# A graph layer with routed experts: unpadded first-pass tiles, 24 closing tiles without scatter, and finished rows scattered from the expert tiles

## The chip, the cores and the metric

The kernel runs on one core of a Trainium2 chip. The metric is the device time of one execution in microseconds (us). The engines are PE (TensorE), DVE (VectorE), ACT (ScalarE), POOL (GpSimd) and SP (SyncE); PEld is TensorE's weight load. POOL issues the indirect DMAs, SP and ACT issue the plain ones. L12 is line 12 of the kernel before.

## The reference

There are 3125 nodes with 256 features and 53125 directed edges, sorted by destination, each with 256 features. The layer is a message passing step followed by a mixture of 32 experts with top-1 routing, both residual.

```python
H = layernorm(x); raw = concat([H[idx], E, H[idx] + E, H[idx] * E])     # per edge, 1024 wide
m_fwd  = raw(idx=src) @ W_fwd.T  + b_fwd      # summed over the edges at dst
m_back = raw(idx=dst) @ W_back.T + b_back     # summed over the edges at src
agg = (segment_sum(m_fwd, dst) + segment_sum(m_back, src)) / max(count, 1)
x = x + layernorm(leaky_relu(agg) + H) * gamma + beta
xf = layernorm(x); e = argmax(xf @ router_w.T + router_b)               # one of 32 experts
out = x + relu(relu(xf @ W1[e] + b1[e]) @ W2[e] + b2[e])
```

The weights are applied after the sums: for every node the kernel needs the sum of H, of E and of H*E over its edges, once by destination and once by source, and the count.

## The kernel before, in words

Nodes are cut into 25 blocks of 128 (`NBLK`); each block has 769 sums per node for each direction in the large tensor `arena`. Edges are handled in tiles of 128, 440 tiles (`TILES`) in each of two passes, eight to a loop turn (`UNROLL`), so 55 turns (`GROUPS`). A tile belongs to one block: a one-hot matrix (edge by node of the block) times the tile's 512 columns `[H row, E row]` and 257 columns `[product, 1]` gives its sums.

**First pass, by destination.** The edges lie in order of destination, and each block's edges are padded to whole tiles. SP (`load_tiles`, L323) loads a tile's six words per edge (`to_table`, keys and indices) and its edge rows. POOL (`first_pass`, L498) gathers the H rows by source (`gather`, L483) and, three tiles later, scatters the edge rows with their key into a second table ordered by source (`send`, L489; `rows_by_src`, called `from_dram`). ACT (`keyed`, L601) turns a key into a one-hot matrix with five activations that wait for one another (L607, L610, L613, L595, L598), in a ring of four. DVE forms the product (`product`, L886), adds the tile's sums to the block (L920), and for every two tiles works out the scatter's target rows (L893 to L899): an edge that lies outside the tile's block gets a row beyond the table, and the scatter leaves it out. TensorE runs the matmuls (L1202, L1203). A tile's buffer is loaded again when its matmul is done and its scatter has landed (semaphores `mm_done`, `sent`).

**Second pass, by source.** SP loads whole tiles of the scattered table (L357). It begins when all scatters have landed (L352, 353). POOL gathers H rows by destination. The rest is as above, without scatter.

**Tables.** They are built ahead of the passes by DVE, TensorE and ACT: where each block's tiles begin, which block a tile belongs to (`tile_blk_i`), the first edge and node of a tile (`first_e`, `first_n`), and the table rows that SP loads (`tile_rows_i`). If the edges turn out unsorted (`flag_i`), a slower branch is taken.

**Blocks.** 25 turns transpose the sums, apply the weights, and make x1 (the row after the first residual) and its normalized row xn in `arena`, in columns 0:256 and 256:512 of the block. TensorE and DVE find each node's expert and its slot in a table ordered by expert, each expert padded to whole tiles (56 tiles, `FT`).

**Experts.** ACT had filled that table (`rows_by_expert`, `xs_dram`) with padding by one DMA during the first pass (L626), after the weights were turned. POOL scatters the xn rows into it, 25 indirect DMAs (L533). SP loads four tiles at a time into two buffers (`load_rows`, L400). For a tile, TensorE transposes the rows (`rows_T`, L1281), ACT copies them out (L678), TensorE applies the first layer (L1298), ACT the bias and relu (L684), TensorE the second layer (L1306), DVE the relu into `y2` (`results`, L1108). After four tiles SP writes `y2` to `outputs_by_expert` (L412), and DVE waits for that (`ys_out`) before it writes `y2` again. When all is written, POOL gathers the outputs by slot, 25 indirect DMAs (L543), DVE adds x1 (L1130) and SP writes the output (L417).

## Time and profile before

| | us |
|---|---|
| median of 3 runs (2280.32 to 2282.66) | 2282.55 |
| the profiled execution | 2279.39 |
| its span, first to last instruction | 2277.5 |
| PE busy | 1669.1 (73%) |
| DVE busy | 1508.5 (66%) |
| POOL busy | 1374.9 (60%) |
| ACT busy | 1178.4 (52%) |

The mean granted clock of TensorE is 0.875 of full speed. The shares are averages over stages with different limits. The chain that ended last gives PE 29%, "issue" (time in which an engine waits for nothing that the profile shows) 24%, POOL 21% and DMA 12%. A row of the timeline holds the start, the duration, engine and line, what is written from what, and in brackets the idle time ahead of it with what ended it.

### The profile page before, as it was taken

To read this page: it belongs to the slowest core of one execution; us is meant where nothing else is said; L and a number is where in the kernel's file an instruction comes from. 1 tells how busy PE (TensorE), PEld (TensorE's weight loads), DVE (VectorE), ACT (ScalarE), POOL (GpSimd) and SP (SyncE) were. 2 spreads that over 40 slices of the span, in tenths; PEclk is the share of its full clock that TensorE was granted. 3 is DMA by queue.
4 is the path that set the end of the run, shared out by engine and by line. 5 is a ranking of instruction groups with operands and counts; after the bars stand their busy time and mean duration, and the time that the engine had idled before them with its cause. 6 is when DMAs were issued, how large, how long until landed. Compare 5 with 4: busy or idle time off the path is not lost.

```text
span 2277.5 us, 38849 instructions
## 1 busy us (share of the span) xinstructions
PE 1669.1 (73%) x5336; PEld 983.0 (43%) x5336; DVE 1508.5 (66%) x3241; ACT 1178.4 (52%) x3433; POOL 1374.9 (60%) x1437
## 2 busy tenths in 40 slices
PE   5566666666676666666765999999999978882681
PEld 1233333333333333323332555555555557771571
DVE  6464655665666556555655899999999957775132
ACT  6456566655665666656665455555555534330240
POOL 3376777777777777777777777777777710002204
PEclk6688788888887888889888999999999999996795
DMA  5557555555555555555554666676667721150344
GB/s 184 187 150 253 150 152 153 149 151 150 150 152 149 154 152 151 152 153 153 150 153 118 190 203 196 204 202 200 204 199 204 193 53 33 32 99 26 120 149 134
DMA packets 299054, 347.70 MB, mean 153 GB/s; under 512 B 113321, under 2 KB 252787, under 8 KB 297745
## 3 DMA queue, kind: packets, MB, share of 16 engines
q1 hardware_dynamic: 231224, 158.05, 25.8%
q0 software_dynamic: 66144, 176.68, 25.4%
q10 hardware_dynamic: 1654, 12.64, 1.4%
q8 instruction: 10, 0.16, 0.0%
q14 instruction: 22, 0.18, 0.0%
HBM read 260.17 MB, written 90.28 MB: 154 GB/s over the span
## 4 chain that ended last, share of the span: by engine, by line
PE 29%; issue 24%; POOL 21%; DMA 12%; DVE 9%; DVEq 1%; POOLq 1%; SPq 1%; ACT 0%; ACTq 0%
PE ps L1202 16%; POOL X L485 11%; POOL rows_by_src L494 8%; PE ps L1203 8%; DMA X<-h_rows,X 4%; DMA rows_by_src<-X,slot_to 2%; DMA outputs_by_expert<-X 2%; DMA X<-to_table 2%; PE ps L1227 1%; POOL rows_by_expert L533 1%; POOL X L543 1%; PE ps L1298 1%; DVE X L983 1%; DMA arena<-in_dst_dram 1%; DVE arena L934 1%
## 5 line engine op out<-in xcount | busy, mean ns | idle before, releaser
L1202 PE MATMUL ps<-X,PROH 128*128 128x512 f32 x1760 | 1024.5, 666 | 423.4 <-DVE PROH L905 422.5
L485 POOL DMA_INDIRECT X<-h_rows,X x880 | 844.5, 960 | 344.7 <-issue 222.6
L920 DVE TENSOR_TENSOR arena<-arena,ps 128x769 f32 x880 | 835.5, 949 | 30.0 <-PE ps L1203 28.2
L598 ACT ACTIVATE PROH<-dist,ones_m 128x128 f32<-128x128 f32 x880 | 353.4, 402 | 602.1 <-PE ps L1203 570.3
L905 DVE TENSOR_TENSOR PROH<-X 128x256 f32<-128x256 f32 x880 | 376.6, 428 | 412.8 <-DMA X<-h_rows,X 303.9
L1202 PEld LDWEIGHTS ps<-X,PROH 128*128 128x128 f32 x1760 | 346.9, 209 | 560.6 <-DVE PROH L905 513.8
L1203 PEld LDWEIGHTS ps<-PROH 128*128 128x128 f32 x1760 | 362.4, 206 | 483.1 <-issue 483.1
L1203 PE MATMUL ps<-PROH 128*128 128x257 f32 x1760 | 563.8, 404 | 0.0
L494 POOL DMA_INDIRECT rows_by_src<-X,slot_to x440 | 444.1, 1009 | 149.1 <-issue 126.8
L595 ACT ACTIVATE dist<-iota_f,key_blk 128x128 f32<-128x128 f32 x440 | 176.7, 401 | 14.3
L595 ACT ACTIVATE dist<-iota_f,X 128x128 f32<-128x128 f32 x440 | 170.7, 388 | 11.6 <-DMA X<-rows_by_src 11.6
L613 ACT ACTIVATE key_blk<-key_dst,first_n 128x1 f32<-128x1 f32 x440 | 129.6, 295 | 53.9
L1227 PE MATMUL ps<-w_gnn,X 128*128 128x256 f32 x600 | 140.4, 384 | 0.0
L607 ACT ACTIVATE late<-X,first_e 128x1 f32<-128x1 int32 x440 | 123.8, 281 | 29.3 <-DMA X<-to_table 22.1
L527 POOL TENSOR_TENSOR arena<-arena,X 128x256 f32 x25 | 17.7, 708 | 198.9 <-DMA arena<-in_x_dram 198.9
L610 ACT ACTIVATE key_dst<-late,X 128x1 f32<-128x1 f32 x440 | 129.6, 295 | 14.4
L1227 PEld LDWEIGHTS ps<-w_gnn,X 128*128 128x128 f32 x600 | 110.5, 191 | 13.6 <-DVE X L979 0.5
L543 POOL DMA_INDIRECT X<-outputs_by_expert,rows x25 | 25.2, 1010 | 120.0 <-DMA outputs_by_expert<-X 112.7
L1112 DVE TENSOR_SCALAR X<-ps 128x256 f32<-128x256 f32 x56 | 23.7, 423 | 102.2 <-PE ps L1306 61.4
L678 ACT ACTIVATE X<-ps 128x256 f32<-128x256 f32 x56 | 21.5, 383 | 86.5 <-PE ps L1287 86.5
L893 DVE SCALAR_TENSOR_TENSOR outside<-key_blk 128x2 f32<-128x2 f32 x220 | 34.3, 156 | 37.1 <-ACT key_blk L613 29.4
L533 POOL DMA_INDIRECT rows_by_expert<-arena,rows x25 | 25.8, 1034 | 49.9 <-DVEq L1079 42.6
(212 smaller groups left out, 979.4 us busy)
## 6 DMA issues: line engine op xcount, KB each, us to landing
X<-rows_by_src SPq DMA_DIRECT2D x440, 129.0 KB
X<-in_edge_attr_dram SPq DMA_DIRECT2D x440, 128.0 KB, 2.3
X<-h_rows,X POOLq DMA_INDIRECT x880, 2.9
rows_by_expert<-w_gnn ACTq DMA_DIRECT2D x1, 7168.0 KB, 24.1
X<-rows_by_expert SPq DMA_DIRECT2D x14, 512.0 KB, 3.9
outputs_by_expert<-X SPq DMA_DIRECT2D x14, 512.0 KB, 3.1
X<-to_table SPq DMA_DIRECT2D x440, 3.0 KB
rows_by_src<-X,slot_to POOLq DMA_INDIRECT x440
```

The source lines that it names most:

```text
L485: g.indirect_dma_start(out=Xv[:, u, at_:at_ + D], out_offset=None, in_=table_rows[:, :], in_offset=bass.IndirectOffsetOnAxis(ap=Xi[:, u, 2 ...
L494: g.indirect_dma_start(out=from_dram[:, :], out_offset=bass.IndirectOffsetOnAxis(ap=slot_to[:, u:u + 1], axis=0), in_=Xv[:, u, D:D + SENT] ...
L595: a.activation(dist[:, (u % 2) * P:(u % 2 + 1) * P], iota_f[:, :], ACT.Square, bias=key).then_inc(dist_ready, 1)
L598: a.activation(OHv[:, u % RING, :], dist[:, (u % 2) * P:(u % 2 + 1) * P], ACT.Relu, scale=-1.0, bias=ones_m[:, 0:1]).then_inc(oh_ready, 1)
L607: a.activation(late[:, w:w + 1], Xi[:, u, 2 * D + EDGE:2 * D + EDGE + 1], ACT.Relu, scale=-1.0, bias=first_e[:, bass.ds(n, 1)]).then_inc(l ...
L610: a.activation(key_dst[:, w:w + 1], late[:, w:w + 1], ACT.Identity, scale=4096.0, bias=Xv[:, u, 2 * D + NDST:2 * D + NDST + 1]).then_inc(k ...
L613: a.activation(key_blk[:, u:u + 1], key_dst[:, w:w + 1], ACT.Identity, bias=first_n[:, bass.ds(n, 1)]).then_inc(key_done, 1)
L905: v.tensor_tensor(PRv[:, u % RING, 0:D], Xv[:, u, 0:D], Xv[:, u, D:2 * D], ALU.mult).then_inc(prod_ready, 1)
L920: v.tensor_tensor(sums, sums, ps[u % RING][:, 0:SW], ALU.add).then_inc(summed, 1)
L1202: nc.tensor.matmul(acc[:, 0:512], OHv[:, u % RING, :], Xv[:, u, 0:2 * D], start=True, stop=True)
L1203: nc.tensor.matmul(acc[:, 512:SW], OHv[:, u % RING, :], PRv[:, u % RING, :], start=True, stop=True).then_inc(mm_done, 1)
L1227: last = nc.tensor.matmul(ps[2][:, 0:D], ST[:, d, kk, :], w_gnn[:, (d * 6 + kk) * D:(d * 6 + kk + 1) * D], start=(d == 0 and kk == 0), sto ...
```

## The change

The first pass keeps 440 tiles, but its first 416 (`MAIN`) are simply 128 edges each in order, without padding; every edge of them is scattered. Such a tile is added to one block; a tile that holds the border between two blocks is computed once more for the next block. These are the last 24 tiles, and they are not scattered. Where a block's border falls on a tile's border, the extra tile matches no edge (`FAR`). The tables follow: the block of a tile, its first edge, and the test for the scatter, which now leaves out only what lies before all (8192 in place of 127.5). The unsorted branch stays as it was.

At the end, the table by expert holds 513 words a row: x1, xn and the node's number; the padding's number is beyond the output. The fill comes from a small row, prepared by POOL. The table is loaded into four buffers in `arena`. DVE forms relu(second layer) + x1 in one operation into one of eight buffers, and POOL scatters the 128 rows by the node's number into the output, 56 indirect DMAs; numbers beyond the output are left out. A buffer is loaded again when the scatters of its four tiles have landed. `outputs_by_expert`, its writing and gathering, the last additions and the last writes are gone.

```diff
+XR = 2 * D + 1
+XB = 4
+MAIN = -(-E // P)
+FAR = 65536.0
...
-        xs_dram = dram("rows_by_expert", (FT * P, D))
-        ys_dram = dram("outputs_by_expert", (FT * P, D))
+        xs_dram = dram("rows_by_expert", (FT * P, XR))
...
                         sp.wait_ge(mm_done, k * UNROLL + u + 1)
-                        if not isinstance(k, int):
+                        if sends is not None:
+                            sp.wait_ge(sent[u], 16 * sends)
+                        elif not isinstance(k, int):
                             sp.wait_ge(sent[u], k16)
...
                 load_tiles(0, True)
-                with sp.Fori(1, GROUPS) as k:
+                with sp.Fori(1, MAIN // UNROLL) as k:
                     load_tiles(k, True)
+                with sp.Fori(MAIN // UNROLL, GROUPS) as k:
+                    load_tiles(k, True, MAIN // UNROLL)
+                for u in range(UNROLL):
+                    sp.wait_ge(sent[u], 16 * (MAIN // UNROLL))
...
             def load_rows(k):
-                if k >= 2:
-                    sp.wait_ge(f_xT, ES * (k - 1))
-                sp.dma_start(xt2[k % 2], xs_dram[k * ES * P:(k + 1) * ES * P, :].rearrange("(s p) d -> p s d", p=P)
-                             ).then_inc(xt_in[k % 2], 16)
...
+                if k >= XB:
+                    for t in range((k - XB) * ES, (k - XB + 1) * ES):
+                        sp.wait_ge(out_done[t % YG], 16 * (t // YG + 1))
+                sp.dma_start(xt2[k % XB], xs_dram[k * ES * P:(k + 1) * ES * P, :].rearrange("(s p) d -> p s d", p=P)
+                             ).then_inc(xt_in[k % XB], 16)
...
+            g.memset(pad_row[:, 0:XR - 1], 0.0).then_inc(pad_ready, 1)
+            g.memset(pad_row[:, XR - 1:XR].bitcast(I32), 1 << 20).then_inc(pad_ready, 1)
...
+            def rests_of_blocks():
+                with g.Fori(16 * (MAIN // UNROLL + 1), 16 * GROUPS + 1, 16) as loads:
+                    for u in range(UNROLL):
+                        g.wait_ge(const_ready, CONSTS)
+                        g.wait_ge(meta_in[u], loads)
+                        gather(u, SRC, h_dram, 0, got[u])
+
             with g.If(sorted_reg == 1):
-                first_pass(False)
+                first_pass(False, MAIN // UNROLL)
+                rests_of_blocks()
...
+            g.wait_ge(x1_done, NBLK)
+            g.iota(node_id, pattern=[[P, NBLK]], base=0, channel_multiplier=1).then_inc(ids_ready, 1)
...
-                    in_=S0[0:n, b, D:2 * D], in_offset=None).then_inc(xs_out, 16)
+                    in_=S0[0:n, b, 0:XR], in_offset=None).then_inc(xs_out, 16)
...
+            for t in range(FT):
+                g.wait_ge(f_oc, t + 1)
                 g.indirect_dma_start(
...
+                    out=out[:, :], out_offset=bass.IndirectOffsetOnAxis(
+                        ap=xt2[t // ES % XB][:, t % ES, XR - 1:XR].bitcast(I32), axis=0),
+                    in_=yg[:, t % YG, :], in_offset=None, bounds_check=N - 1, oob_is_err=False).then_inc(out_done[t % YG], 16)
...
-            a.wait_ge(wt_read, 6)
-            a.dma_start(xs_dram.rearrange("(p g a) w -> p g (a w)", p=P, a=8),
-                        w_gnn[:, 0:8 * D].rearrange("p (g w) -> p g w", g=1).broadcast_to([P, FT // 8, 8 * D])
+            a.wait_ge(pad_ready, 2)
+            a.dma_start(xs_dram.rearrange("(p g) w -> p g w", p=P),
+                        pad_row.rearrange("p (g w) -> p g w", g=1).broadcast_to([P, FT, XR])
                         ).then_inc(xs_init, 16)
...
-            done(v.tensor_scalar(past[0:B, :], tile_n[0:B, :], at_part[0:B, TO:TO + 1], None, ALU.is_ge))
...
-                    v.scalar_tensor_tensor(outside[:, :], key_blk[:, u:u + 2], P - 0.5, key_blk[:, u:u + 2],
+                    v.scalar_tensor_tensor(outside[:, :], key_blk[:, u:u + 2], 8192.0, key_blk[:, u:u + 2],
...
-                if t % ES == 0 and t:
-                    v.wait_ge(ys_out, 16 * (t // ES))
+                if t >= YG:
+                    v.wait_ge(out_done[t % YG], 16 * (t // YG))
                 v.wait_ge(f_o, t + 1)
-                v.tensor_scalar(y2[:, t % ES, :], f_o_ps[t % 3], 0.0, None, ALU.max).then_inc(f_oc, 1)
+                v.scalar_tensor_tensor(yg[:, t % YG, :], f_o_ps[t % 3], 0.0, xt2[t // ES % XB][:, t % ES, 0:D],
+                                       ALU.max, ALU.add).then_inc(f_oc, 1)
...
-                v.tensor_tensor(y, y, S0[0:n, b, 0:D], ALU.add).then_inc(out_ready, 1)
```

On POOL, the end of the first pass's loop for sorted edges and what follows it, before (L485 a gather of H rows, L494 a scatter of edge rows, L499 the loop's end; the loop runs 55 times):

```order
L485 DMA X<-h_rows,X 128x256 [waits meta_in7,const_ready]
L494 DMA rows_by_src<-X,slot_to 56320x258 [waits slot_known4,edges_in4,const_ready]
L494 DMA rows_by_src<-X,slot_to 56320x258 [waits slot_known4,edges_in5,const_ready]
L494 DMA rows_by_src<-X,slot_to 56320x258 [waits slot_known6,edges_in6,const_ready]
L494 DMA rows_by_src<-X,slot_to 56320x258 [waits slot_known6,edges_in7,const_ready]
L499 REGISTER_ALU
L499 COMPARE_AND_BRANCH
L511 UNCONDITIONAL_BRANCH
```

The same place in the changed kernel (L487 the gather, L496 the scatter; the first loop runs 52 times, the second, L514, three times):

```order
L496 DMA rows_by_src<-X,slot_to 56320x258 [waits slot_known6,edges_in6,const_ready]
L496 DMA rows_by_src<-X,slot_to 56320x258 [waits slot_known6,edges_in7,const_ready]
L501 REGISTER_ALU
L501 COMPARE_AND_BRANCH
L514 UNCONDITIONAL_BRANCH
L487 DMA X<-h_rows,X 128x256 [waits meta_in0,const_ready]
L487 DMA X<-h_rows,X 128x256 [waits meta_in1,const_ready]
L487 DMA X<-h_rows,X 128x256 [waits meta_in2,const_ready]
L487 DMA X<-h_rows,X 128x256 [waits meta_in3,const_ready]
L487 DMA X<-h_rows,X 128x256 [waits meta_in4,const_ready]
```

A second loop of eight gathers stands behind the first, with no scatter between them.

On POOL, the end of the program before (L533 the scatter into the table by expert, L543 the gather of outputs; 25 of each):

```order
L533 DMA rows_by_expert<-arena,rows 7168x256 [waits slots_x_ready,xs_init]
L533 DMA rows_by_expert<-arena,rows 7168x256 x24
L543 DMA X<-outputs_by_expert,rows 128x256 [waits ys_out]
L543 DMA X<-outputs_by_expert,rows 128x256 x7
L543 DMA X<-outputs_by_expert,rows 128x256 [waits out_done0]
```

And in the changed kernel:

```order
L540 IOTA arena 128x25 [waits x1_done]
L546 DMA rows_by_expert<-arena,rows 7168x513 [waits slots_x_ready,xs_init,ids_ready]
L546 DMA rows_by_expert<-arena,rows 7168x513 x24
L553 DMA out_dram<-X,arena 3125x256 [waits f_oc] x56
L56 UNCONDITIONAL_BRANCH
```

The gathers behind the expert stage are replaced by scatters that each wait for one tile's result (`f_oc`), so POOL works during the stage.

On SP, the loads of the table by expert before (L403) with the writes of outputs between them (L412):

```order
L403 DMA X<-rows_by_expert 128x4x256 [waits xs_out]
L403 DMA X<-rows_by_expert 128x4x256
L403 DMA X<-rows_by_expert 128x4x256 [waits f_xT]
L412 DMA outputs_by_expert<-X 128x4x256 [waits f_oc]
L403 DMA X<-rows_by_expert 128x4x256 [waits f_xT]
```

And in the changed kernel:

```order
L413 DMA arena<-rows_by_expert 128x4x513 [waits xs_out]
L413 DMA arena<-rows_by_expert 128x4x513 x3
L413 DMA arena<-rows_by_expert 128x4x513 [waits out_done2,out_done3,out_done1,out_done0]
L413 DMA arena<-rows_by_expert 128x4x513 [waits out_done6,out_done7,out_done5,out_done4]
L413 DMA arena<-rows_by_expert 128x4x513 [waits out_done2,out_done3,out_done1,out_done0]
```

The loads are twice as wide, four stand ahead of the first wait, and the wait is for landed scatters in place of transpositions.

## Rows read from the trace of the kernel before

**Rows 1.** Stages: length, PE, PEld, DVE, ACT, POOL busy, clock, DMA share, GB/s.

```profile
90.00:1244.50 1154.50, 761.03 (x1832) 386.28 (x1832) 682.27 (x1545) 705.16 (x2206) 868.55 (x880) 0.85 0.53 155
...
1253.00:1830.00 577.00, 570.76 (x1744) 328.22 (x1744) 544.77 (x869) 303.61 (x871) 416.11 (x437) 1.00 0.69 198
...
190.00:200.00 10.00, 6.54 (x18) 3.18 (x17) 6.00 (x14) 6.30 (x20) 7.56 (x8) 0.93 1.02 395
...
2131.00:2232.70 101.70, 84.04 (x560) 76.98 (x560) 32.42 (x109) 41.66 (x112) 0.00 (x0) 0.94 0.42 132
```

**Rows 2.** Groups by line, POOL: busy us, mean ns | idle before.

```profile
L485 POOL DMA_INDIRECT X<-h_rows,X x880 | 844.5, 960 | 344.7 <-issue 222.6
...
L494 POOL DMA_INDIRECT rows_by_src<-X,slot_to x440 | 444.1, 1009 | 149.1 <-issue 126.8
```

**Rows 3.** Timeline of POOL, last groups of the first pass and first gather of the second.

```profile
1182.87 0.99 POOL L485 DMA_INDIRECT X<-h_rows,X  x1 [0.30 <-issue]
...
1203.52 0.99 POOL L485 DMA_INDIRECT X<-h_rows,X  x1 [0.30 <-issue]
...
1243.49 0.98 POOL L494 DMA_INDIRECT rows_by_src<-X,slot_to  x1 [0.30 <-issue]
...
1248.91 0.99 POOL L485 DMA_INDIRECT X<-h_rows,X  x1 [4.43 <-DMA X<-rows_by_src]
```

**Rows 4.** Timeline of ACT, first activation of two successive tiles of the first pass.

```profile
1233.33 0.28 ACT L607 ACTIVATE late<-X,first_e 128x1 f32<-128x1 int32 x1
...
1235.18 0.28 ACT L607 ACTIVATE late<-X,first_e 128x1 f32<-128x1 int32 x1
```

**Rows 5.** Timeline of PE, last tile of the first pass and first of the second.

```profile
1242.56 0.59 PE L1203 MATMUL ps<-PROH 128*128 128x257 f32 x2
...
1252.88 2.08 PE L1202 MATMUL ps<-X,PROH 128*128 128x512 f32 x2 [9.73 <-DVE PROH L905]
```

**Rows 6.** DMA issues by line: count, KB each, median us to landing.

```profile
X<-in_edge_attr_dram SPq DMA_DIRECT2D x440, 128.0 KB, 2.3
...
rows_by_expert<-w_gnn ACTq DMA_DIRECT2D x1, 7168.0 KB, 24.1
...
X<-rows_by_expert SPq DMA_DIRECT2D x14, 512.0 KB, 3.9
```

**Rows 7.** Timeline of ACT after the fill of the table by expert was issued.

```profile
203.97 0.29 ACT L607 ACTIVATE late<-X,first_e 128x1 f32<-128x1 int32 x1 [6.55 <-DMA X<-to_table]
```

**Rows 8.** Timeline of all engines, start of the expert stage.

```profile
2121.61 1.56 POOL L533 DMA_INDIRECT rows_by_expert<-arena,rows  x1 [0.30 <-issue]
...
2127.21 10.50 SPq L403 DMA_DIRECT2D X<-rows_by_expert  x3
...
2131.13 2.08 PE L1287 MATMUL ps<-ident,X 128*128 128x128 f32 x8 [18.10 <-DMA X<-rows_by_expert]
...
2136.71 0.42 DVE L1112 TENSOR_SCALAR X<-ps 128x256 f32<-128x256 f32 x1 [39.00 <-PE ps L1306]
...
2138.04 0.61 PE L1287 MATMUL ps<-ident,X 128*128 128x128 f32 x4
...
2139.37 0.61 PE L1287 MATMUL ps<-ident,X 128*128 128x128 f32 x4
...
2144.50 0.42 DVE L1112 TENSOR_SCALAR X<-ps 128x256 f32<-128x256 f32 x1 [3.01 <-DMA outputs_by_expert<-X]
```

**Rows 9.** Timeline of PE late in the expert stage, transpositions of two successive tiles.

```profile
2215.46 1.02 PE L1287 MATMUL ps<-ident,X 128*128 128x128 f32 x4
...
2217.99 1.05 PE L1287 MATMUL ps<-ident,X 128*128 128x128 f32 x4
```

**Rows 10.** Timeline of DVE and POOL, end of the program.

```profile
2232.24 0.42 DVE L1112 TENSOR_SCALAR X<-ps 128x256 f32<-128x256 f32 x1 [0.58 <-PE ps L1306]
...
2235.84 0.99 POOL L543 DMA_INDIRECT X<-outputs_by_expert,rows  x1 [112.67 <-DMA outputs_by_expert<-X]
...
2272.66 0.42 DVE L1130 TENSOR_TENSOR X<-X,arena 53x256 f32<-53x256 f32 x1 [2.95 <-DMA X<-outputs_by_expert,rows]
```

More of the change, by code:

```diff
@@ L140, in gnn_ffn @@
         delta_t = carve(TILES)
-        past = carve(TILES)
+        assert MAIN % UNROLL == 0 and TILES - MAIN == NBLK - 1
         past_h = carve(2 * TILES, BF16)
         at_part = carve(4)
-        jump = carve(P)
         own = carve(3 * NBLK)
@@ L196, in gnn_ffn @@
         b1T = rows[0:NH, 360:360 + NX]
+        pad_row = rows[:, 0:XR]
+        node_id = S0[:, :, 2 * D].bitcast(I32)
         ps = [ctx.enter_context(nc.psum_tensor(f"ps{i}", [P, 1024], F32)) for i in range(4)]
@@ L350, in _ @@
                     load_tiles(k, False)
-            for u in range(UNROLL):
-                sp.wait_ge(sent[u], 16 * GROUPS)
+                for u in range(UNROLL):
+                    sp.wait_ge(sent[u], 16 * GROUPS)
             with sp.Fori(GROUPS, 2 * GROUPS) as k:
@@ L361, in _ @@
             sp.wait_ge(loop_done, 1)
+            sp.wait_ge(xs_init, 16)
             for r, v in ((bf_r, b_fwd), (bb_r, b_back), (ga_r, gamma), (be_r, beta), (rb_r, router_b)):
@@ L496, in send, with first_pass @@
                     in_=Xv[:, u, D:D + SENT], in_offset=None, bounds_check=SLOTS - 1, oob_is_err=False).then_inc(sent[u], 16)
-            def first_pass(gather_edges):
-                with g.Fori(16, 16 * GROUPS + 1, 16) as loads:
+            def first_pass(gather_edges, groups):
+                with g.Fori(16, 16 * groups + 1, 16) as loads:
                     for u in range(UNROLL):
@@ L810, in _ @@
             B = NBLK - 1
+            upto, ends_at, at_tile = sm(8, NBLK), sm(9, NBLK), sm(3, NBLK)
+            done(v.tensor_tensor_scan(upto, ones_m[:, 0:NBLK], tot_ps[TO], 0.0, ALU.mult, ALU.add))
+            done(v.tensor_scalar(sm(5, dt=I32)[:, 0:NBLK], upto, float(P - 1), None, ALU.add))
+            done(v.tensor_scalar(sm(6, dt=I32)[:, 0:NBLK], sm(5, dt=I32)[:, 0:NBLK], 7, None, ALU.logical_shift_right))
+            done(v.tensor_copy(ends_at, sm(6, dt=I32)[:, 0:NBLK]))
+            to_end = tend[0:B, TO * NBLK:TO * NBLK + B]
@@ L815, in _ @@
+            done(v.scalar_tensor_tensor(at_tile[0:B, 0:B], at_tile[0:B, 0:B], in_order[0:B, :], to_end, ALU.mult, ALU.add))
+            done(v.tensor_tensor(own[0:B, 2 * B:3 * B], at_tile[0:B, 0:B], eye, ALU.mult))
             done(v.tensor_reduce(at_part[0:B, 0:3], own[0:B, 0:3 * B].rearrange("p (f b) -> p f b", f=3), AX.X, ALU.add))
-            done(v.tensor_scalar(past[0:B, :], tile_n[0:B, :], at_part[0:B, TO:TO + 1], None, ALU.is_ge))
-            for d in (TO, FROM):
-                done(v.tensor_scalar(past_h[0:B, d * TILES:(d + 1) * TILES], tile_n[0:B, :], at_part[0:B, d:d + 1], None,
-                                     ALU.is_ge))
@@ L820, in _ @@
-            v.tensor_scalar(jump[0:B, :], ones_m[0:B, :], at_part[0:B, 2:3], None, ALU.mult).then_inc(past_ready, 1)
+            for d, t0, t1, f in ((TO, 0, MAIN, TO), (TO, MAIN, TILES, 2), (FROM, 0, TILES, FROM)):
+                ins = v.tensor_scalar(past_h[0:B, d * TILES + t0:d * TILES + t1], tile_n[0:B, t0:t1], at_part[0:B, f:f + 1],
+                                      None, ALU.is_ge)
+                if d == TO:
+                    done(ins)
+                else:
+                    ins.then_inc(past_ready, 1)
@@ L1124, in _ @@
                     results(t - 2)
-            for b in range(NBLK):
-                n = P if b < NBLK - 1 else TAIL
-                v.wait_ge(y_in[b % YG], 16 * (b // YG + 1))
-                y = yg[0:n, b % YG, :]
-                v.tensor_tensor(y, y, S0[0:n, b, 0:D], ALU.add).then_inc(out_ready, 1)
         @block.tensor
@@ L1157, in _ @@
             B = NBLK - 1
-            nc.tensor.matmul(delta_ps, jump[0:B, :], past[0:B, :], start=True, stop=True)
             for d in (TO, FROM):
@@ L1311, in _ @@
             for i in range(6):
-                nc.tensor.matmul(f_o_ps[i % 3], ident[:, :], arena[:, 0:D], start=True, stop=True)
+                nc.tensor.matmul(f_o_ps[i % 3], ident[:, :], w_gnn[:, 0:D], start=True, stop=True)
             rows_T(0)
```

73 lines of the change are left out of this document (29 added, 44 removed).

## Prediction

> **What bounds the kernel now.** I read the busy table by stage first, then one engine at a time in the stages that the diff touches. The first pass runs from 90 to 1244.5 us, the second from 1253 to 1830, the expert layers from 2131 to 2232.7 [rows 1]; what follows up to 2277.5 is the gather of the finished rows and their writing.
>
> In the first pass no compute engine is full (PE 761 of 1154.5 us, DVE 682, ACT 705), and POOL shows 868.5 us of work [rows 1]. The reader is to see in POOL's own rows that it is full all the same: each indirect DMA keeps it 0.96 us (gather) or 1.01 us (scatter) [rows 2], 0.30 us of issue lies ahead of each, and nothing else does [rows 3]. A group of eight tiles takes 1203.52 - 1182.87 = 20.65 us for 16 such DMAs, 2.58 us a tile [rows 3]. **POOL's issue rate sets the first pass.**
>
> Between the passes there is a hole. POOL's last scatter starts at 1243.49, its next gather waits 4.43 us for a load of the scattered rows [rows 3], and TensorE goes from its last tile at 1242.56 to 1252.88 with nothing, and starts again slowly: 2.08 us for the pair of 512-column matmuls [rows 5]. In the second pass a tile takes 577 / 437 = 1.32 us (POOL's count is the tiles), with PE at 570.8 of 577 us and the clock at 1.00 [rows 1].
>
> In the expert stage 56 tiles take 101.7 us, 1.82 each, although two successive tiles start their transpositions 1.33 us apart (2138.04, 2139.37) [rows 8]. The difference is the one output buffer of four tiles: VectorE sits 3.01 us until the write to DRAM has landed [rows 8]. Then comes a tail on POOL: the last result at 2232.24, the first gather of outputs at 2235.84, the last addition at 2272.66, the end at 2277.5 [rows 10].
>
> **First pass.** Edges are loaded by SP directly [rows 6], so the branch for sorted edges is taken and the 24 scatterless tiles exist. Until then nothing changes in POOL's work per tile, so its 52nd group ends where it ended: 1182.87 is the start of the third group from the end, after 416 tiles. From there to the first matmul of the second pass the kernel before needs 1252.88 - 1182.87 = 70.0 us: 62 us of tiles and the hole.
>
> Now POOL has 24 gathers only, 1.26 us each with issue. What is late next is ScalarE: its five activations on a padded key follow one another, 1235.18 - 1233.33 = 1.85 us a tile [rows 4], while PE and DVE could go near the second pass's 1.32. ScalarE enters with four one-hot matrices in its ring, a lead of 4 x (1.85 - 1.32) = 2.1 us. So 24 x 1.85 - 2.1 = 42.3 us, after 4 us from the first gather to its matmul (1248.91 to 1252.88) [rows 3, 5]. The hole shuts, because all scatters have landed some 40 us before the second pass's loads; I leave 2.5 us for VectorE, which prepares no product across the loop's end. First matmul of the second pass: 1182.87 + 4 + 42.3 + 2.5 = 1231.7, **21.2 us earlier**, and TensorE comes in warm, which saves about half of the 2.08 us [rows 5], 1.0. Together **22.2 us**. Bounds: at 1.32 us a tile 33 us would be saved; if VectorE's key steps and slow spells of TensorE push the tile to 2.2 us, 12 (52.8 us in place of 42.3). I take the value at ScalarE's row because nothing in the change shortens that chain.
>
> Setup: three more small operations on VectorE ahead of the rank products, and one of 24x440 fewer: +0.2 us. The larger table work behind them is hidden by the write of the edge table, and the two fills of the pad row by POOL's wait for the first load.
>
> **The fill of the expert table.** It grows from 7.17 MB to 14.7 MB, and its descriptors shrink from 8 KB to 2 KB. Before, the fill landed in 24.1 us [rows 6]; in its middle the engines were full (share 1.02, 395 GB/s) [rows 1], and ScalarE waited 6.55 us for a key load [rows 7]. Most of that hid behind POOL's backlog; I put the loss at some 3.5 us. At the same rate the fill now takes 49 us, at half of it 98. Bounds for the change: nothing or a small gain (-3.5), if the pass gets its 155 GB/s beside it, and +22, if the pass runs at a bit over half its speed for 49 us. I take **+4.5**, nearer the known stall than the far end. The Trainium skill (DMA: Bandwidth & Descriptors, Queues, rings and completion order) says that each DMA engine goes round between its queues a packet at a time. By that smaller packets would leave the loads a larger share, and the sum would be some 8 us lower; no row here shows a fill of 2 KB rows, so I stay with the bounds.
>
> **Expert stage.** The scatter into the table keeps its 25 DMAs; each row has twice the bytes. The last one, at 2121.61, is followed by SP's first load at 2127.21 and the first transposition at 2131.13 [rows 8]. A load is now 1.05 MB instead of 0.52, whose median landing was 3.9 us [rows 6]; between no more and twice as much I take +1.9, and +1 for the wider scatter: first transposition at 2134.0, first result 5.6 us behind it as now (2131.13 to 2136.71) [rows 8], at 2139.6.
>
> Then three engines meet. PE needs 1.33 us a tile [rows 8]; POOL's new scatter into the output 1.01 + 0.30 = 1.31 [rows 2, 3]; VectorE one 0.42 us operation as before. The write to DRAM that stopped VectorE is gone. What is late next is the window of 16 tiles: a load waits until four scatters have landed. Scatter about 4 us, load 5.8, two tiles of lead and the chain to a result about 4.5: 14.3 us, against 13 tiles x 1.33 = 17.3 that pass before the loaded tile is due. It fits with 3 us to spare. With 1.34 us a tile the last result starts at 2139.6 + 55 x 1.34 = 2213.3. Behind it are 0.42 us, the last scatter (1.0, and up to 4.6 until it has landed, as from 2121.61 to 2127.21 [rows 8]) and the end: about 2219. **58.4 us** less than 2277.5, of which 20 come from the cadence and the rest from the tail, whose 25 gathers, additions and writes are gone.
>
> **Sum.** -22.2 + 0.2 + 4.5 - 58.4 = -75.9. The profiled execution took 2279.39 us (span 2277.5), so 2203.5; the median of the runs lies 3.2 us higher, and I say **2204**.
>
> **Rivals.**
> (a) The fill hurts: +22 instead of +4.5, 2221. For: the load that came 6.55 us late [rows 7], twice the bytes. Against: the pass needs little over half of the DMA engines (share 0.53) [rows 1]. 0.20.
> (b) Loads set the expert stage: rows of 2052 bytes, 14.7 MB. If each load takes twice the 3.9 us and they follow one another, 14 x 7.8 = 109 us instead of 75: 2238. Against: at 395 GB/s [rows 1] the whole is 37 us. 0.07. The Trainium skill (DMA: Bandwidth & Descriptors, How a descriptor splits into AXI transactions) says that a descriptor starting off a 256-byte boundary also fetches the bytes before it; worked out from it, 2052-byte rows cost on average some 8% more, an estimate, which speaks for (b) but not for a doubling.
> (c) The scatterless tiles run at 1.32 us: ScalarE's lead is used better than I think. 33 instead of 22.2: 2193. 0.12.
> (d) TensorE is granted half its clock in the expert stage: from 2215.46 to 2217.99 a tile took 2.53 us there [rows 9], against 1.34. For all 56 tiles +67: 2271. Against: with POOL at 1.31 and PE at 1.33 PE hardly pauses. 0.05.
> (e) Slower than before: the window becomes the clock of the expert stage. A load waits for scatters, the scatters for results, the results for the load; if the round of 16 tiles takes longer than 16 x 1.34 = 21.4 us, all three engines idle. It makes the kernel slower from 16 x (1.34 + 75.9/56) = 43 us a round on; at 48, 3.0 us a tile, 2297. Against: its pieces add up to a third of that [rows 6, 8]. 0.02.
> (f) The change doesn't do what it says: were the edges unsorted to the kernel, all 440 tiles would scatter and only the expert stage would gain: 2226. Against: SP's 440 edge loads [rows 6]. 0.01.
>
> **How the numbers follow.** The forecast has 0.53. Range 2184 to 2238: down to (c) with a fill that costs nothing, up to (a) with some of (b); left out are (d), (e) and rare sums, under 0.2. A measurement of this kernel tells about 0.2%, 4.6 us, from no change. All but (e) are faster by more: faster 0.97, same 0.01, slower 0.02.
>
> **What would show it.** Right: POOL's group of eight stays at 20.65 us up to the 52nd, then gathers alone; ScalarE without idle in the 24 tiles, 1.85 us apart; TensorE without a hole before the second pass. In the expert stage transpositions 1.33 us apart throughout, VectorE never waiting for a scatter, 56 scatters with about 1.3 us between starts, and an end some 5 us behind the last result. Wrong: a first pass that lags before its 52nd group ends (the fill), TensorE waiting for a load every fourth tile (b), tiles 2.5 us apart at a clock of 0.5 (d), SP's loads far behind the scatters they wait for (e).

## The result and the profile after

The changed kernel takes 2264.22 us (median of 4 runs, 2263.12 to 2266.19) beside 2282.35 us for the kernel before in the same comparison: a ratio of 0.9925, interval 0.9911 to 0.9939. It is faster, by 18 us where 78 were forecast, and its time lies outside the range of 2184 to 2238. The profiled execution took 2263.97 us, with a span of 2262.2.

The spans can be cut at four events that both traces show: the start of POOL's 53rd group in the first pass, the last scatter into the table by expert, the first transposition of the expert stage, and the end.

| stretch | before, us | after, us | difference | predicted |
|---|---|---|---|---|
| start to POOL's 53rd group (setup, and the fill) | 1182.87 | 1226.16 | **+43.3** | +4.7 |
| to the last scatter into the table (24 tiles, second pass, blocks) | 938.7 | 918.1 | -20.7 | -22.2 |
| to the first transposition (scatter lands, first load) | 9.5 | 27.5 | **+18.0** | +2.9 |
| to the end (56 tiles and what follows) | 146.4 | 90.5 | -55.9 | -61.3 |
| sum | 2277.5 | 2262.2 | -15.3 | -75.9 |

The two large misses are both in transfers that write the wider rows of the table by expert. The DMA issues of the changed kernel, with KB each and median us to landing (of before: [rows 6]):

```profile
rows_by_expert<-rows ACTq DMA_DIRECT2D x1, 14364.0 KB, 106.6
arena<-rows_by_expert SPq DMA_DIRECT2D x14, 1026.0 KB, 6.2
...
out_dram<-X,arena POOLq DMA_INDIRECT x56, 3.9
rows_by_expert<-arena,rows POOLq DMA_INDIRECT x25, 17.2
```

The fill has twice the bytes and takes 4.4 times as long (24.1 before). The stages of the changed kernel while it lies in the queues, and while the scatter into the table lands (length, busy time of PE, PEld, DVE, ACT, POOL, then clock, DMA share, GB/s):

```profile
181.00:211.00 30.00, 15.55 (x32) 8.20 (x32) 12.04 (x28) 13.69 (x44) 11.92 (x12) 0.72 1.02 208
211.00:285.00 74.00, 33.74 (x58) 13.96 (x59) 23.35 (x54) 27.29 (x82) 32.02 (x33) 0.68 1.08 222
2112.00:2145.00 33.00, 5.46 (x12) 3.82 (x12) 6.33 (x13) 0.00 (x0) 25.17 (x25) 0.55 0.93 119
2145.00:2166.00 21.00, 0.00 (x0) 0.00 (x0) 0.00 (x0) 0.00 (x0) 0.78 (x1) 0.50 0.74 119
```

The reader is to see the two last columns side by side. In [rows 1] the engines were full (1.02) at 395 GB/s; here they are as full and move 208 to 222. From 2112 on, with no transfer but the scatter in progress, they are busy 0.93 and 0.74 of the time at 119 GB/s. They are busy without moving much: slow packets, not many bytes.

POOL's timeline during the fill and at the beginning of the 24 last tiles:

```profile
211.18 0.99 POOL L487 DMA_INDIRECT X<-h_rows,X  x1 [3.73 <-DMA X<-to_table]
...
219.14 0.94 POOL L487 DMA_INDIRECT X<-h_rows,X  x1 [4.15 <-DMA X<-to_table]
...
247.16 0.99 POOL L487 DMA_INDIRECT X<-h_rows,X  x1 [1.13 <-DMA X<-to_table]
...
284.74 0.99 POOL L487 DMA_INDIRECT X<-h_rows,X  x1 [1.49 <-DMA X<-to_table]
...
309.54 0.99 POOL L487 DMA_INDIRECT X<-h_rows,X  x1 [0.31 <-issue]
...
1224.87 0.98 POOL L496 DMA_INDIRECT rows_by_src<-X,slot_to  x1 [0.30 <-issue]
1226.16 0.98 POOL L487 DMA_INDIRECT X<-h_rows,X  x1 [0.30 <-issue]
```

POOL waits for the key loads ahead of nearly every gather; the groups from 211.18 and from 247.16 take 36.0 and 37.6 us in place of 20.65 [rows 3]. By 309.54 the delay is nearly complete (41.5 us behind the same group before, at 268.04), and POOL, which sets this pass, never makes it up.

The 24 tiles and the border between the passes, on ACT and PE (beside [rows 4, 5]):

```profile
1250.35 0.28 ACT L618 ACTIVATE late<-X,first_e 128x1 f32<-128x1 int32 x1
...
1252.21 0.28 ACT L618 ACTIVATE late<-X,first_e 128x1 f32<-128x1 int32 x1
```

```profile
1270.87 1.02 PE L1219 MATMUL ps<-X,PROH 128*128 128x512 f32 x2
...
1274.21 1.12 PE L1219 MATMUL ps<-X,PROH 128*128 128x512 f32 x2 [1.88 <-DVE PROH L928]
1275.17 0.83 PE L1220 MATMUL ps<-PROH 128*128 128x257 f32 x2
1275.80 1.91 PE L1219 MATMUL ps<-X,PROH 128*128 128x512 f32 x2
```

ACT's tiles are 1.86 us apart. The pass ends at 1274.21, where PE waits 1.88 us for VectorE's first product of the new pass; that is 48.05 us after the first of the 24 gathers, where 70.0 were needed before and 48.8 forecast.

The expert stage (beside [rows 8, 10]):

```profile
2144.23 1.56 POOL L546 DMA_INDIRECT rows_by_expert<-arena,rows  x1 [0.30 <-issue]
2165.97 19.03 SPq L413 DMA_DIRECT2D arena<-rows_by_expert  x5
2171.72 2.07 PE L1304 MATMUL ps<-ident,arena 128*128 128x128 f32 x8 [36.18 <-DMA arena<-rows_by_expert]
...
2178.12 0.61 PE L1304 MATMUL ps<-ident,arena 128*128 128x128 f32 x4
2178.26 1.02 POOL L553 DMA_INDIRECT out_dram<-X,arena  x1 [32.48 <-DVE X L1135]
...
2179.45 0.61 PE L1304 MATMUL ps<-ident,arena 128*128 128x128 f32 x4
...
2253.72 0.98 POOL L553 DMA_INDIRECT out_dram<-X,arena  x1 [0.30 <-issue]
```

From the last scatter to the first load there are 21.7 us (5.6 before, 6.6 forecast). Behind the load the stage does what was said: 5.75 us to the first transposition, tiles 1.33 us apart, no wait of VectorE for a write. The 56 scatters take 75.5 us from the first start to the last, 1.37 each, and 8.5 us follow.

### The profile page after: what moved, and what is told of

It is laid out like the page before. It is cut to its first block, busy times and chain, and to the rows that moved or that the text cites. A ratio compares the mean times of both kernels' runs of the same rounds, so it can differ in the third digit from the quotient of the medians.

```text
span 2262.2 us, 38864 instructions
## 1 busy us (share of the span) xinstructions
PE 1676.0 (74%) x5334; PEld 978.3 (43%) x5334; DVE 1496.5 (66%) x3222; ACT 1180.1 (52%) x3433; POOL 1386.4 (61%) x1447
## 4 chain that ended last, share of the span: by engine, by line
PE 29%; issue 22%; POOL 19%; DMA 16%; DVE 9%; ACT 1%; DVEq 1%; POOLq 1%; SPq 1%; ACTq 0%
PE ps L1219 16%; POOL X L487 10%; PE ps L1220 8%; POOL rows_by_src L496 7%; DMA rows_by_src<-X,slot_to 4%; DMA X<-to_table 4%; DMA X<-h_rows,X 4%; PE ps L1244 1%; POOL rows_by_expert L546 1%; DMA rows_by_expert<-arena,rows 1%; DVE X L1006 1%; DMA arena<-rows_by_expert 1%; DMA X<-rows_by_src 1%; DMA arena<-in_dst_dram 1%; DVE arena L957 1%
## 5 line engine op out<-in xcount | busy, mean ns | idle before, releaser
L487 POOL DMA_INDIRECT X<-h_rows,X x880 | 848.4, 964 | 387.5 <-issue 219.0
L496 POOL DMA_INDIRECT rows_by_src<-X,slot_to x416 | 420.9, 1012 | 145.0 <-issue 120.1
L553 POOL DMA_INDIRECT out_dram<-X,arena x56 | 55.1, 984 | 53.8 <-DVE X L1135 38.3
L1135 DVE SCALAR_TENSOR_TENSOR X<-ps,arena 128x256 f32<-128x256 f32 x56 | 23.8, 425 | 91.3 <-PE ps L1323 91.1
L689 ACT ACTIVATE X<-ps 128x256 f32<-128x256 f32 x56 | 21.5, 384 | 103.9 <-PE ps L1304 103.6
L1304 PE MATMUL ps<-ident,arena 128*128 128x128 f32 x224 | 35.9, 285 | 37.1 <-DMA arena<-rows_by_expert 37.1
```

What stands on the lines that cost most here:

```text
L487: g.indirect_dma_start(out=Xv[:, u, at_:at_ + D], out_offset=None, in_=table_rows[:, :], in_offset=bass.IndirectOffsetOnAxis(ap=Xi[:, u, 2 ...
L496: g.indirect_dma_start(out=from_dram[:, :], out_offset=bass.IndirectOffsetOnAxis(ap=slot_to[:, u:u + 1], axis=0), in_=Xv[:, u, D:D + SENT] ...
```

## The experiments

**The two halves alone.** The first kernel is the kernel before with the first pass of the change only; the second has the expert stage and its table only.

```diff
 e1, beside the changed kernel
-            a.dma_start(xs_dram.rearrange("(p g) w -> p g w", p=P), pad_row...
+            a.dma_start(xs_dram.rearrange("(p g a) w -> p g (a w)", p=P, a=8), w_gnn[:, 0:8 * D]...
-                    in_=S0[0:n, b, 0:XR], in_offset=None).then_inc(xs_out, 16)
+                    in_=S0[0:n, b, D:2 * D], in_offset=None).then_inc(xs_out, 16)
...
 e2, beside the changed kernel
-                first_pass(False, MAIN // UNROLL)
-                rests_of_blocks()
+                first_pass(False)
```

> The unpadded first pass with its 24 scatterless tiles alone; table, fill and expert stage as in the kernel before. If the two parts add up and the fill of the wide table is what took the gain, the first pass gains its 22 us here: 2282 - 22 = 2260 us, and the loss at the fill is no longer there (group 53 of the first pass starts at about 1183 us, as before). Rival, that the 22 us were an artefact of a pass that was already late: 2275 to 2282.

> The wide table, its fill and the direct scatter into the output alone; the first pass as before. If the parts add up: 2264 + 22 = 2286 us, so slower than the kernel before by about 4 us, with POOL losing some 43 us to the fill. Rival, that fill and scatterless tiles only hurt together: 2225 to 2240.

Measured: 2257.35 us (ratio 0.9902, interval 0.9885 to 0.992) and 2284.72 us (1.002, 1.0008 to 1.0031), beside 2280.36. So the first pass, priced at 22 us, brings 23, and the expert stage with its table, priced at a gain of 54, costs 4; the two add up to what the whole change brings. Its own trace has the fill landing after 101.0 us and the scatter after 16.3.

**The fill behind the passes.** The fill of 2052-byte rows is taken out of the first pass and issued by ScalarE after the first turn of the blocks.

```diff
-            a.dma_start(xs_dram..., pad_row...).then_inc(xs_init, 16)      # first pass
             for i in range(DEPTH):
                 turn(i)
+                if i == 0:
+                    a.dma_start(xs_dram..., pad_row...).then_inc(xs_init, 16)
```

> The changed kernel with the same fill (same bytes, same rows of 2052 bytes) issued by ScalarE behind its first turn of the block stage instead of in the first pass. If the fill costs its 43 us by taking turns with SP's loads in the first pass: 2264 - 43 = 2221, at most 10 more for loads of the block stage that it delays; group 53 of the first pass starts at 1183 us, and the scatter into the table still lands some 20 us after its last issue. Rival, that the fill's DMA time is paid wherever it stands: above 2245.

Measured: 2253.59 us (0.9884, 0.9867 to 0.99). The rival held. POOL's 53rd group starts at 1181.25, so the 43 us of the first pass were the fill's. (The kernel before, at 1182.87, had lost no more than some 2 us to its own fill, where I had put 3.5.) But at the new place the fill takes 89.6 us, and the first blocks' loads wait behind it: POOL waits some 16 us a block, 8 later. POOL in the blocks, the second to fourth and two later ones:

```profile
1838.93 0.97 POOL L537 TENSOR_TENSOR arena<-arena,X 128x256 f32 x1 [16.28 <-DMA arena<-in_x_dram]
1855.76 0.64 POOL L537 TENSOR_TENSOR arena<-arena,X 128x256 f32 x1 [15.85 <-DMA arena<-in_x_dram]
1873.98 0.64 POOL L537 TENSOR_TENSOR arena<-arena,X 128x256 f32 x1 [17.59 <-DMA arena<-in_x_dram]
...
1941.65 0.64 POOL L537 TENSOR_TENSOR arena<-arena,X 128x256 f32 x1 [8.19 <-DMA arena<-in_x_dram]
1950.38 0.72 POOL L537 TENSOR_TENSOR arena<-arena,X 128x256 f32 x1 [8.09 <-DMA arena<-in_x_dram]
```

Moving the fill moves most of its cost; 11 us are won. The question became why it is slow.

**Row lengths.** Ahead of the unchanged rest, ten fills of about 14.7 MB (one of 16.5) and eight sets of 25 scatters were run one after another, with other row lengths (the edit is abridged; each trial was measured once).

```diff
+FILLS = words, rows: (2048,14) (1026,28) (256,112) (512,56) (513,56) (514,56) (516,56) (520,56) (528,56) (576,56)
+for w, g in FILLS: sp.dma_start(trial rows of w words, arena[:, 0:w] broadcast to g rows); wait
+for w in (256, 258, 512, 513, 514, 516, 528, 576): 25 indirect scatters of 128 rows of w words; wait
```

> The changed kernel with a prologue on idle engines: ten fills of 14.7 to 16.5 MB, one after the other, in rows of 8192, 4104, 1024, 2048, 2052, 2056, 2064, 2080, 2112 and 2304 bytes, then eight sets of 25 indirect scatters with rows of 1024, 1032, 2048, 2052, 2056, 2064, 2112 and 2304 bytes. Only the prologue's own times count. If rows whose length is no multiple of 64 are slow: 2052 and its neighbours up to 2080 take 70 to 105 us per fill and 45 to 53 us per set of scatters, 2048, 2112 and 2304 about 40 and 33. If bytes alone count (rival): all fills within 15% of one another, and the scatters of 2048 bytes as slow as those of 2052. If rows above 2048 bytes are cut in two: 2112 and 2304 are as slow as 2052, and 2048 is not.

The fills of 2112, 2080, 2064, 2056, 4104, 2052 and 2048 bytes a row, then the scatters of 2048, 2052, 2056 and 2064:

```profile
fill_i<-arena SPq DMA_DIRECT2D x1, 14784.0 KB, 40.7
fill_h<-arena SPq DMA_DIRECT2D x1, 14560.0 KB, 40.7
fill_g<-arena SPq DMA_DIRECT2D x1, 14448.0 KB, 43.9
fill_f<-arena SPq DMA_DIRECT2D x1, 14392.0 KB, 53.2
fill_b<-arena SPq DMA_DIRECT2D x1, 14364.0 KB, 81.2
fill_e<-arena SPq DMA_DIRECT2D x1, 14364.0 KB, 94.9
...
fill_d<-arena SPq DMA_DIRECT2D x1, 14336.0 KB, 39.7
...
scat_c<-arena POOLq DMA_INDIRECT x25, 2.7
scat_d<-arena POOLq DMA_INDIRECT x25, 20.1
scat_e<-arena POOLq DMA_INDIRECT x25, 2.8
scat_f<-arena POOLq DMA_INDIRECT x25, 2.8
```

Four more bytes in a row make the fill 2.4 times as long, and sixteen more cost 4 us. It is not the bytes, and not the number of rows: rows of 1024 bytes, twice as many, took 43.9. Nor must a row be a multiple of 64 bytes, as one theory had it: 2064 and 2080 (40.7) are not.

**Longer rows in the kernel.** Three unused words in each row (e5); then the same with the fill behind the passes, and with the fill in 28 DMAs of 256 rows, one a turn of the first pass; and the 28 DMAs with the 513-word rows of the change.

```diff
-XR = 2 * D + 1
+XR = 516
+ID = 2 * D
...
+            with a.Fori(W_GROUP, W_GROUP + FILLS) as k:        # e7, e8: in place of the one fill
+                keyed(k)
+                a.dma_start(xs_dram[bass.ds((k - W_GROUP) * (FT * P // FILLS), FT * P // FILLS), :]..., pad_row...).then_inc(xs_init, 16)
```

> The changed kernel with rows of 516 words in the table by expert (2064 bytes, the last three words unused) in place of 513 (2052 bytes); the fill stands where it stood. Theory (the length of a row in bytes is what made the fill and the scatter slow; 2064 went at full speed in the trial of row lengths): the fill lands in 45 to 60 us in place of 106.6, POOL's 53rd group of the first pass starts 5 to 15 us after 1182.9 in place of 43 after it, and from the last scatter into the table to SP's first load there are 5.6 to 8 us in place of 21.7. 2264.2 - (43 - 10) - 15 = 2216, 2208 to 2224. Rival (the number of packets or of bytes costs, whatever the length): the fill still lands in over 85 us, the 53rd group starts after 1215, and the time is 2250 to 2265.

> The kernel with the fill behind the two passes (2253.6), with rows of 2064 bytes. Theory (row length): the fill lands in 45 to 60 us in place of 89.6, so that half of the 32 us that POOL lost at the blocks' loads is left, and the scatter into the table gets its 15 us back: 2253.6 - 16 - 15 = 2223, 2214 to 2230. If a fill of 2064-byte rows hides better in the first pass than in the block stage this is slower than the run with the fill in its old place, by up to 10 us. Rival (packets or bytes): 2245 to 2255.

> Rows of 2064 bytes, and the fill cut into 28 DMAs of 256 rows, one issued by ScalarE at the end of each turn of the first pass from the fifth on. Theory (what is left of the fill's cost is that it takes all DMA engines at one time while loads wait behind it): a piece is worth about 44 / 28 = 1.6 us of all DMA engines in a turn of 20.65 us that leaves 0.47 of them idle, so the fill costs nothing and not even the 3.5 us that I put on the fill of the kernel before: the 53rd group starts at 1180 to 1184, and the time is 2264.2 - 43 - 15 = 2206, 2200 to 2211. Rival (the fill's packets cost the loads the same wherever they run, or the 28 issues hold ScalarE up): no better than the run with one fill of 2064-byte rows, within 3 us of it or above it.

> The changed kernel's own rows of 2052 bytes, with the fill cut into 28 DMAs, one a turn of the first pass. Theory (the 43 us were lost because one slow fill held the DMA engines for 105 us together): a piece takes 95 / 28 = 3.4 us of all engines in 20.65 us, which fits, so the first pass is not delayed by more than 5 us, but the scatter into the table still lands 20 us after its last issue: 2264.2 - 43 + 2 = 2223, 2216 to 2229. Rival (a slow piece delays its turn as much as its share of the whole fill did): 43 us are lost in 28 pieces of 1.5 us, 2258 to 2268.

| rows, fill | us | ratio to before (interval) | 53rd group at | last scatter to first load |
|---|---|---|---|---|
| 2052 bytes, one (the change) | 2264.22 | 0.9925 (0.9911 to 0.9939) | 1226.16 | 21.7 |
| 2064, one (e5) | 2217.57 | 0.9709 (0.9689 to 0.9728) | 1192.69 | 8.4 |
| 2064, behind the passes (e6) | 2210.91 | 0.9683 (0.9667 to 0.9699) | 1181.39 | 8.4 |
| 2064, 28 pieces (e7) | 2211.46 | 0.9683 (0.9663 to 0.9703) | 1190.72 | 8.4 |
| 2052, 28 pieces (e8) | 2229.58 | 0.9758 (0.9741 to 0.9774) | 1190.47 | 27.1 |

Twelve bytes a row are worth 47 us. The same stages as above in e5, during the fill:

```profile
181.00:211.00 30.00, 15.63 (x32) 7.64 (x32) 12.63 (x31) 18.35 (x57) 15.13 (x15) 0.79 1.01 336
211.00:240.00 29.00, 16.71 (x37) 7.90 (x38) 14.98 (x34) 15.27 (x46) 18.29 (x18) 0.85 1.07 360
```

The engines are as full as before, at 336 to 360 GB/s in place of 208 to 222. The four runs cross the two costs: without the slow rows the scatter lands in 8.4 us whatever the fill does, and with the fill spread out even slow rows leave the first pass nearly alone (e8), but pay at the scatter. e6 came out 3 us under what I had allowed, e7 (2211.46 for 2200 to 2211) and e8 (2229.58 for 2216 to 2229) just above it. e7 missed its 2206 by 5 us: its first pass begins at 97.42 in place of 91.5, for a reason that lies ahead of the fill. e8's begins late too, at 96.86, so 5.3 of the 7.6 us by which its 53rd group is behind the kernel before aren't the fill's. VectorE in e7:

```profile
43.76 5.59 DVE L852 TENSOR_SCALAR small<-small 128x25 f32<-128x25 f32 x1
48.94 0.41 DVE L854 MEMSET arena<- 125x425 f32 x1
```

An operation of 25 elements a partition, 0.25 us in e5, took 5.59 (5.63 in e8). It ended at 49.35, when POOL's 19 fills of the sums and the fill of the padding row behind them had ended (49.31):

```profile
36.43 12.42 POOL L458 MEMSET arena<- 128x769 f32 x19 [30.31 <-DVE X L840]
48.77 0.54 POOL L459 MEMSET rows<- 128x516 f32 x1
```

**POOL's fills later, and rows of 2112 bytes.** POOL's fills of the sums wait for the small VectorE operations; then also rows of 528 words.

```diff
-            g.wait_ge(past_ready, 1)
+            g.wait_ge(shift_ready, 1)
             for a0 in range(MEMBER_END, FROM_AT, SW):
                 g.memset(arena[:, a0:min(a0 + SW, FROM_AT)], 0.0).then_inc(zeroed, 1)
```

> The kernel with rows of 2064 bytes and the fill spread over 28 turns (2211.5), in which the first pass began 5.9 us later (97.42 in place of 91.5) because a VectorE operation of 25 elements took 5.59 us in place of 0.25 and ended when POOL's 19 fills of the sums ended. Here POOL's fills wait until that operation and the two behind it are over (45 us in place of 36). Theory (the two engines stood in each other's way): the operation takes 0.25 us again, the first pass begins at 91 to 92, 2211.5 - 5.9 = 2205.6, 2203 to 2209. Rival (the operation waits for something else, or POOL's fills now delay the later VectorE operations): 2210 to 2217.

> The kernel of the run before, with rows of 528 words (2112 bytes, a multiple of 64) in place of 516. Theory (2064 bytes have already brought all that the length can bring; 2112 has 2.3% more bytes): 2205 to 2210, within 3 us of the run before. Rival (rows that share a piece of 64 bytes still cost: 43.9 us against 40.7 for the fill in the trial of row lengths, 8.4 us from last scatter to first load against 5.6 before): 3 to 5 us faster, 2200 to 2203.

Measured: 2208.51 us (0.9664, 0.9648 to 0.9679) and 2208.93 us (0.9662, 0.9647 to 0.9676). The small operation takes 0.18 us in both, and in e11 the 53rd group starts at 1184.59, 6.1 us earlier than in e7; at the end 3 us of that are left, which the intervals don't tell from nothing. With nothing of POOL's beside it the operation is short; why it is held up in e7 and e8 and not in e5, where the same fills run beside it, no run shows. 2112 bytes give nothing over 2064. These two, e6 and e7 can't be told apart; they are the fastest versions here, some 3.3% under the kernel before.

**ScalarE's chain in the 24 tiles.** In e5, two activations that nothing reads are added to each of the last 24 tiles.

```diff
+            for j in range(2):
+                a.activation(spare[:, ...], Xi[:, u, 2 * D + EDGE:...], ACT.Relu, scale=-1.0, bias=first_e[:, bass.ds(n, 1)])
             a.activation(late[:, w:w + 1], ...)
```

> The kernel with rows of 2064 bytes (2217.6), and in the last 24 tiles of the first pass ScalarE does two further activations of 128 x 1 a tile that nothing reads. Theory (ScalarE's chain of five activations sets these 24 tiles): 24 x 2 x 0.28 = 13.4 us are added, 2229 to 2232. Rival (VectorE's steps, TensorE or the loads set them, and ScalarE's chain only seems full because it waits inside): 0 to 4 us, 2217 to 2222.

Measured: 2226.31 us (0.9749, 0.973 to 0.9767), 8.7 us over e5 (0.9709, 0.9689 to 0.9728) and between the two ranges. ACT in this kernel:

```profile
1230.05 0.46 ACT L622 ACTIVATE spare<-X,first_e 128x1 f32<-128x1 int32 x2
1230.42 0.28 ACT L624 ACTIVATE late<-X,first_e 128x1 f32<-128x1 int32 x1
...
1232.65 0.28 ACT L624 ACTIVATE late<-X,first_e 128x1 f32<-128x1 int32 x1
```

The pair pushes the chain back by 0.37 us (1230.05 to 1230.42), not 0.56, as the two overlap; a tile takes 2.23 us in place of 1.86, and 24 x 0.37 = 8.9 us. What was added to ScalarE came out at the end: its chain sets these tiles.

**Which property of the row.** Trial fills of 7168 rows again, with the pitch of the table (the words from the start of one row to the start of the next) apart from the words written. The edit is abridged. Each figure is one transfer. With the trial above, 512/512 was done twice (39.7 and 39.8) and 513/513 three times (94.9 to 116.9).

```diff
+sp.dma_start(trial.rearrange("(p g) w -> p g w", p=P)[:, :, at:at + n], arena[:, 0:n] broadcast to 56 rows); wait
```

> The changed kernel with ten trial fills ahead of everything else, one at a time, each of 7168 rows from SBUF into a table of its own; the rest of the kernel is unchanged, and its time grows by the trials. A trial is pitch of the table in words / words written in each row: 512/512, 513/513, 528/513, 513/512, 528/512, 516/513, 516/512, 528/516, 512/512 read from one word further in SBUF, and 528/513 written from the row's sixteenth word on. From the trial of row lengths: 512/512 about 40 us, 513/513 about 95. Theory S (where a row starts in memory: off a 16-byte boundary it is slow): 513/512 and the last one about 95, 528/513 and 516/513 40 to 45. Theory L (a row length that isn't a multiple of 16 bytes, wherever it starts): 528/513, 516/513 and the last one about 95, 513/512 about 40. Theory E (either end off the boundary): all four about 90 or more. Theory N (two rows that are written close in time meet in one piece of memory): 513/512 about 95, 528/513 and the last one 40 to 45. 528/512, 516/512, 528/516 and the reading from one word further 40 to 45 by all of them; if the last of these is slow, the reading side is to blame and not the writing.

> The changed kernel with ten trial fills of zeros and two trial scatters ahead of everything else, as in the trial of pitch and length. Fills as pitch / words written @ first word: 528/512@1, 528/513@1, 528/511@1, 528/512@8, 528/512@4; then a table of 513 words a row written in two DMAs, all even rows and then all odd rows (half the bytes each); then 513/513, 514/513 and 520/513. Scatters of 25 DMAs of 128 rows of 513 words into a table of 513 words a row: first to rows that lie next to one another (25 successive rows from each partition), then to every second row, so that no neighbour is ever written. Theory N (two rows that lie in the same small piece of memory delay one another): all fills of pitch 528 take 39 to 44 us, the two half fills 20 to 25 each, 513/513 95 to 117, 514/513 40 to 60, 520/513 40 to 45; the first scatter takes some 66 us and the second 34. Theory E (a row that starts and ends within pieces of memory is slow by itself, whatever its neighbours): 528/512@1 and 528/513@1 take 80 us or more, the half fills 47 to 58 each, and both scatters 60 us or more.

| pitch/words written @ first word | us | | us |
|---|---|---|---|
| 512/512, also read from one word further | 39.8, 39.7 | 528/512 @1 | 49.8 |
| 513/513 | 116.9, 97.4 | 528/513 @1 | 51.4 |
| 513/512 | 103.9 | 528/511 @1 (ends on a multiple of 64 bytes) | 39.7 |
| 528/513 | 43.0 | 528/512 @4, @8 | 50.6, 40.7 |
| 528/513 @15 (ends on a multiple of 64 bytes) | 40.7 | 513/513, even rows, then odd | 36.3 + 35.1 |
| 516/513, 516/512 | 55.1, 43.3 | 514/513, 520/513 | 57.7, 51.3 |
| 528/512 | 39.7 | 528/516 | 43.1 |

Boundaries are counted from the table's start. The odd length does little harm where the row starts on a 64-byte boundary (43.0) or ends on one (40.7), so neither start nor length alone is it, and the reading side isn't either. With no neighbour near (a pitch of 528 words), a row that starts and ends off a 32-byte boundary costs a quarter more (49.8, 51.4, and 50.6 from byte 16 on), one that starts and ends on one nothing (40.7). At a pitch of 513 words, where rows touch or lie one word apart, the fill costs more than twice (97 to 117), and less if the neighbours are written apart (71 for the two halves). But nearness doesn't set the price by itself: 514/513, one word apart too, took 57.7, rows of 2056 bytes that touch 53.2, and rows of 4104 bytes that touch 81.2. Both theories hold in part, and neither in full. What these trials do show is a case without the cost: every fill of 7168 rows of about 2 KB that start and end on multiples of 32 bytes took 39.7 to 40.7 us. The scatters of 2052-byte rows don't settle it: POOL waited 34.4 us behind its 25 in the trial of row lengths, but 5.95 behind the same 25 here, into another table, and 3.0 where no neighbour was written. In the kernel itself they landed slowly in all seven traces with such rows (16.3 to 23.1 us in the median). What exactly stalls stays open.

## Why the prediction was wrong, point by point

- **The fill, +4.5, failed.** The 53rd group came 43.3 us later, beyond the far bound of 22, and a first pass that lags was the sign of being wrong that I had named for it. That bound had the pass run at a bit over half its speed for 49 us. It did run so (36 to 38 us a group in place of 20.65), but for some 105 us: I had named 98 us for a fill at half the rate and then made the bound without it; with it the bound would have been 44. What I had no reason for, and what came, was a rate below half: rows of 513 words wrote at 0.42 of the rate of rows of 512 (94.9 against 39.7 us). e5 shows the size: with 2064-byte rows the group comes 9.8 us later, which the bounds hold. The Trainium skill (DMA: Bandwidth & Descriptors, Queues, rings and completion order) says that each DMA engine goes round between its queues a packet at a time. By it I had worked out a sum 8 us lower, which I didn't use; the traces show no such gain, as the pass lost more to rows of 2052 and of 2064 bytes (43.3 and 9.8 us) than to the fill before.
- **The scatter into the table, +1, failed** for the same reason: 16 us measured (21.7 after 5.6), 2.8 with 2064-byte rows (8.4).
- **Rival (a) named the place, not the cause or the size**; rival (b) looked for the 2052 bytes on the reading side. The loads were well: 6.2 us in the median, two short waits of TensorE (0.68 and 0.27 us) at the transpositions. From the Trainium skill's account of transactions that start off a 256-byte boundary (DMA: Bandwidth & Descriptors, How a descriptor splits into AXI transactions) I had worked out 8%, an estimate, for these loads. The cost that came was in writing, where 2052-byte rows took 140% more than rows of 2048. Another of the Trainium skill's pages (Collectives: The Full Stack, Rules for kernel authors) has buffers aligned to 32 bytes, to keep the hardware from reading before it writes. The trials agree in part: at a pitch of 528 words, rows off a 32-byte boundary at both ends cost more (50.6 us from byte 16 on, 40.7 from byte 32 on), rows off it at one end hardly (43.0, 40.7); no run here shows what the memory does inside.
- **The 24 tiles, -22.2, held**: 48.05 us in place of 70.0, with ScalarE 1.86 us a tile, and e10 shows that its chain is what sets them, so rival (c), 1.32 us a tile, did not come. -20.7 of it were left at the last scatter into the table.
- **The first load, 5.8, and the cadence, 1.33 to 1.34, held** (5.75, 1.33). The whole stage took 90.5 us where 85 were forecast: POOL's scatters came at 1.37 us on average, 2 us more over 55, and 8.5 us followed the last one, where I had put some 5.
- **The window of 16 tiles** cost no more than the two short waits for loads, so rival (e) did not come; nor did (d), as the tiles stayed 1.33 us apart but for a few. Nor did (f): 416 tiles scatter.
- The sum has a slip of its own: 2203.5 for the profiled execution and 3.2 more for the median make 2206.7, not 2204.
- With 2064-byte rows the same change lands at 2217.6, inside the range; that was not the kernel that was forecast.

## What to carry to other kernels

Look at the length of a row in bytes before its number of bytes: a table in memory with an odd word appended to each row wrote at less than half the rate here, and three more words of padding gave back 47 us of a 2264 us kernel. When the DMA share is 1 but GB/s is low, ask what the packets look like before moving the transfer elsewhere; moved, it delayed other loads and won 11 us of 43. And price a transfer that runs beside a pass by the engine that sets this pass: POOL had no slack, so each wait for a key load stayed in the end.

## What the runs showed of the hardware

- Fills of 7168 rows: 39.7 us at 2048 bytes a row, 94.9 to 116.9 at 2052, 53.2 at 2056, 43.9 at 2064, 40.7 at 2080 and 2112; 3584 rows of 4104 bytes took 81.2. Rows of 513 words in a table with a pitch of 528 words took 43.0.
- POOL's issue of a scatter is the same for rows of 1024 and 2052 bytes, 0.97 us and 0.30 between; the whole delay is behind it, in the landing.
- Beside POOL's fills of 128 x 769 pieces, a VectorE operation of 128 x 25 took 5.59 and 5.63 us in two traces (e7, e8), where it ended with the fill of the padding row behind the last of them, and 0.24 or 0.25 in seven others (before, after, e1, e3, e5, e6, e10). The Trainium skill (SBUF — State Buffer, SBUF: two separate sides) says that a VectorE operation in a two-port mode and a GpSimd operation share a port pair, which the one that starts first holds for a whole instruction while the other is blocked. The trace agrees in part: the operation was held up over several of POOL's fills, and in e5 the same one ran beside them in 0.25 us.
